# A third score bank, own places for the first batch, normalisation on ScalarE and the query's low part on GpSimd

## The chip, the cores and the metric

The kernel runs on one core of one Trainium2 chip. The metric is the device time of one execution in microseconds (us), as the median of several runs. The engines are TensorE (PE; its weight loads are the rows called PEld), VectorE (DVE), ScalarE (ACT), GpSimd (POOL) and SyncE (SP), which issues nearly all DMAs.

## What is computed

Two blocks of gated cross attention, each followed by a gated feed-forward part, over 8 batches of 512 rows of 512 numbers in float32:

```python
x = x + tanh(g_xattn[0]) * attention16(layernorm(x), ctx, bias b and a length mask)   # 16 heads of 32
x = x + tanh(g_ffn[0])   * tanh(layernorm(x) @ weight @ aux1 @ aux2 + bias)
x = x + tanh(g_xattn[1]) * attention8(layernorm(x), ctx, a bias and a key mask)       # 8 heads of 64
x = x + tanh(g_ffn[1])   * ffn(layernorm(x))      # fake-quantised gate, up and down weights, 1536 wide
```

Attention is `softmax(Q K^T / sqrt(dh) + bias) V`, with keys in the first and values in the second half of `ctx`. The last feed-forward part takes the maximum over the whole tensor several times, so it is a second program block behind the first. The change touches the first block only.

## The kernel before

**Phases and slots.** The first block runs 16 phases, one for each attention layer and batch: (layer 0, batch 0), (0, 1), (1, 0), and from then on (0, b), (1, b-1) alternately, and (1, 7) last. A phase has four groups of 128 channels and each group four slots, so a phase is 16 slots. The class `Plan` (lines 79 to 226) writes the order of all work by slot. `BASE` is a phase's first slot; `GAPS` puts 18 slots without scores ahead of phase 2 and ahead of the last phase. A slot is only a place in each engine's order: an empty slot takes no time.

**One slot.** TensorE makes the scores S (`scores`, L345; four heads of one matmul each in layer 0, two heads of two matmuls each in layer 1), from which VectorE takes the row maxima out of PSUM (`maximum`, L558). Six slots later it makes the turned scores ST with the maximum as two more rows (`turned_scores`, L361), ScalarE takes their exponent (`exponent`, L487), TensorE multiplies with the values (`values`, L377), and GpSimd adds the exponents in pairs of slots (`add`, L707) for the row sums. Its order in a slot (`pe_steps`) is S0, ST0, S1, ST1, the other S, then PV, then up to two "x jobs", then the two transposes `sumT` and `back` of a finished group.

**PSUM.** Of eight banks, 0 and 1 hold S, sumT and back in turn (`d_bank`), 2 to 5 are two pairs for ST (`pair`), 6 is for PV and 7 is `the_x_bank`. An x job (transposed maxima `maxT`, row sums `sums`, the transposed tiles `qT` and `fT`, the feed-forward product `f` in two halves of 256 columns, and the 16 `fold` jobs at the start that multiply the three weight matrices) goes to bank 7 from place 1 of a slot, or to a pair from place 0. A score may start once VectorE has read the score two before it.

**The chains of a tile.** For each tile of 128 rows VectorE makes mean and variance (`statistics`, L623), GpSimd the reciprocal root (`root`, L717 and L719), VectorE the normalised tile (`normalise`, L636). A query tile is then transposed (qT); ScalarE copies its high part to `cq` (L515), VectorE subtracts it to get the low part (`low_of_q`, L577), and SP stores both (`q_store`, L812). When all four tiles lie in DRAM, `q_rows` (L824) reads them back as rows. A feed-forward tile goes fT, f, tanh, `add_ffn` (L645), and then into the query chain of layer 1. The y tiles of layer 1 are normalised, measured (`y_size`, L651) and stored (L842, L844). Keys are loaded (`k_load`, L775), split on ScalarE (L531) and GpSimd (L724), stored and read back in rows (L796).

**The order of the queues.** Every engine works its list strictly in order and waits at semaphores. In a slot ScalarE does the exponents, then the value copy, then the x jobs; GpSimd its adds, roots and key parts as the plan lists them; VectorE the maxima, then `low_of_q`, then sumT and back, then statistics and norms.

**The start.** SP issues 15 small constant loads (L848 to L857), then the first four x tiles. VectorE prepares the masks before it takes the first tile. One pair of places `cq` and one `ck` serve all tiles and key groups. The three weight matrices (1 MB each, L869) are loaded just ahead of the first key rows.

Of the kernel before, what the change touches and what calls it, by code (L numbers as in the profile page):

```python
# [54 lines left out]
GAPS = 18, 18  # L55
# [21 lines left out]
class Plan:  # L77


    def __init__(self):  # L80
# [20 lines left out]
        self.chains(0)  # L101
        self.chains(1)
        for stage, i, half in ((st, i, half) for st in (0, 1) for i in range(C) for half in (0, 1)):
            self.claim_x(4 * stage, ("fold", stage, i, half))
# [21 lines left out]
    def query(self, slot, ph, t, kind):  # L126

        at = self.claim_dve(slot, "stats", kind, ph, t)
        self.put(self.pool, at + 1, "rstd", kind, ph, t)
        at = self.claim_dve(at + 1, "norm", kind, ph, t) + 1  # L130
        while any((k, 1) in self.x and self.x[k, 1][0] == "qT" for k in (at - 1, at + 1)) or (at, 1) in self.x:
            at += 1
        self.claim_x(at, ("qT", ph, t), (1,))
        self.put(self.sp, at + 1, "q_store", ph, t)
        return at + 1

    def chains(self, ph):
        layer, b = PHASES[ph]
        s = BASE[ph]
        if not layer:  # L140
            for g in range(G):
                at = s + 4 * g - 11
                self.put(self.sp, at, "k_load", b, g)
                self.put(self.act, at + 1, "k_high", b, g)
                self.put(self.pool, at + 2, "k_low", b, g)
                self.put(self.sp, at + 3, "k_store", b, g)
                self.put(self.sp, s + 4 * g - 6, "k_rows", b, g)
                self.put(self.sp, s + 4 * g - 4, "v_load", b, g)
            at = BASE[PHASE_OF[0, b - 1]] + 12 if b > 2 else 8 if b == 2 else s - 20 if b else s - 17
            for t in range(T):  # L150
                self.put(self.sp, at + (2 if b else 1) * t - 3, "x_load", "q0", b, t)
# [4 lines left out]
        end = s + 4 * (G - 1) + LAG_B + 7  # L156
# [4 lines left out]
        for t in range(T):  # L161
            at = self.claim_dve(end + 1 + t // 2, "stats", "y" if layer else "f", ph, t)
            self.put(self.pool, at + 1, "rstd", "y" if layer else "f", ph, t)
            at = self.claim_dve(at + 1, "norm", "y" if layer else "f", ph, t)
# [5 lines left out]
            for half in (0, 1):  # L170
                at = self.claim_x(at + (1 if half == 0 else 0), ("f", ph, t, half), (1, 0))
            f_end = at + (self.x.get((at, 0)) == ("f", ph, t, 1))
# [7 lines left out]
    def number(self):  # L180
# [3 lines left out]
        self.IN_PAIR = {what for (_, k), what in self.x.items() if k == 0}  # L184
        d, a, v, x = [], [], [], []
        for s in self.slots:
            for what in self.pe_steps(s):
                (d if what[0] in ("S", "sumT", "back") else a if what[0] == "ST" or what in self.IN_PAIR else
                 v if what[0] == "PV" else x).append(what)
        self.D, self.A, self.V, self.X = ({w: n for n, w in enumerate(k)} for k in (d, a, v, x))  # L190
# [6 lines left out]
        for kind in ("stats", "norm"):  # L197
            assert [w[1:] for w in self.NORM] == [w[1:] for w in count(self.dve, kind)]
# [3 lines left out]
        self.Q = {w: n for n, w in enumerate(w for w in self.X if w[0] == "qT")}  # L202
        self.LOAD = count(self.sp, "x_load")
        self.K = count(self.sp, "k_load")
# [22 lines left out]
def phase1(nc, sb, sem, dram, gates, psum, ident):  # L227

    plan = PLAN
    kT = sb("kT", [ROWS_BIAS, 2, H0, S], F32R)  # L230
# [21 lines left out]
    rstd = sb("rstd", [P, 4, 2], F32)  # L252
# [7 lines left out]
    w1t, w2 = p[:, 0, :, :], p[:, 1, :, :]  # L260
    w0t, mid = v[:, 1, :, :], o_sb[:, :, :]
    b_iota, b_row, b_mask = acc[0:8, 0, 0, :], acc[0:8, 0, 1, :], acc[0:8, 0, 2, :]
    b0_in, b1_in = acc[0:8, 0, 3, :], acc[0:8, 1, 3, :]
    b_ones, b_out = acc[0:8, 1, 0:2, :], p[0:8, 2, :, :]
# [5 lines left out]
    d_bank = lambda n: psum[:, n % 2, :]  # L270
    pair = lambda n: psum[:, 2 + 2 * (n % 2):4 + 2 * (n % 2), :]
    o_bank, the_x_bank = psum[:, 6, :], psum[:, 7, :]

    consts_in, weights_in, bias_in = sem("consts_in"), sem("weights_in"), sem("bias_in")
# [5 lines left out]
    x_full, x_act, q_low = sem("x_full"), sem("x_act"), sem("q_low")  # L280
# [4 lines left out]
    k_raw, k_out, q_out = sem("k_raw"), sem("k_out"), sem("q_out")  # L285
# [5 lines left out]
    N_CONSTS = 16 * 14  # L291
# [26 lines left out]

    def filled(eng, what):

        eng.wait_ge(*((a_full, plan.A[what] + 1) if what in plan.IN_PAIR else (x_full, plan.X[what] + 1)))

    def taken(eng, what):

        eng.wait_ge(*((a_free, plan.A[what] + 1) if what in plan.IN_PAIR else (x_act, plan.X[what] + 1)))
# [5 lines left out]
    def pe_program(pe):  # L331
        def scores(ph, g, j, h):
# [6 lines left out]
            if n >= 2:  # L339
                pe.wait_ge(d_free, n - 1)  # L340
# [40 lines left out]
        def x_job(what):  # L381
            kind, ph = what[0:2]
            full = a_full if what in plan.IN_PAIR else x_full
            if what in plan.IN_PAIR:
                n = plan.A[what]
                x_bank = pair(n)[:, 0, :]
                if n >= 2:
                    pe.wait_ge(a_free, n - 1)
            else:
                n = plan.X[what]  # L390
                x_bank = the_x_bank
                pe.wait_ge(x_act, n)
                lows = sum(plan.X[w] < n for w in plan.Q)
                if lows:
                    pe.wait_ge(q_low, lows)
# [24 lines left out]
            elif kind == "f":  # L420
                t, k = what[2:]
                taken(pe, ("fT", ph, t))
                if what == ("f", 0, 0, 0):
                    pe.wait_ge(f_row_in, 16)
                nc.tensor.matmul(x_bank[:, 0:256], ones2[32:34, :], rows[32:34, 256 * k:256 * k + 256], start=True, stop=False)
                for c in range(C):
                    done = nc.tensor.matmul(x_bank[:, 0:256], xnT[:, c, :], w_ffn[:, c, 256 * k:256 * k + 256],  # L427
                                            start=False, stop=(c == C - 1))
# [1307 lines left out]
```

## Time and profile before

| | |
|---|---|
| median of 3 runs | 2450.21 us (2446.21 to 2451.82) |
| the profiled execution | 2461.56 us, span 2459.8 us |
| mean granted TensorE clock | 0.942 |
| busy over the span | PE 2120.8 us (86%), DVE 1557.4 (63%), ACT 1134.5 (46%), POOL 855.7 (35%) |
| first score | at 62.15 us |
| first block ends, about | 1490 us into the span |

Busy times of TensorE are modelled ends of pipelined matmuls, so they hold short waits. An idle time in square brackets is the time before an instruction, with what ended it.

### The profile page before, as it was taken

What the parts mean: (1) busy time and instruction counts of PE and PEld (TensorE: products, weight loads), DVE (VectorE), ACT (ScalarE), POOL (GpSimd) and SP (SyncE); (2) the same over time, 40 slices, a digit from 0 to 9 for tenths busy, and PEclk for the clock granted to TensorE, in tenths of its full rate; (3) what the DMA queues carried; (4) which work ended last, traced back from release to release, by engine and by line L of the source; (5) the groups of instructions that cost most, each with busy time, mean ns of one, the idle gap of its engine ahead of it and who ended that gap; (6) DMA issues with size and microseconds to landing.
All of it is one profiled execution on the core that took longest, in us unless ns stands there. A gap on an engine that the chain in (4) does not pass through costs nothing. (4 is left out here: it accounts for less than half of the span.)

```text
span 2459.8 us, 28683 instructions
## 1 busy us (share of the span) xinstructions
PE 2120.8 (86%) x9951; PEld 1395.6 (57%) x9951; DVE 1557.4 (63%) x2376; ACT 1134.5 (46%) x1275; POOL 855.7 (35%) x682
## 2 busy tenths in 40 slices
PE   0799899999998998999999695999999989139999
PEld 0544454454454554544545353788888768028887
DVE  2567357667657567576675447677746679975554
ACT  1255334445444445445454231222237756875554
POOL 1155425545626535445455323111103347000000
PEclk9999999899999999999999886999999989569999
DMA  6762276466564654665651415456458856954442
GB/s 166 192 167 60 87 174 148 135 151 159 139 159 123 160 149 115 171 155 141 151 144 46 132 43 175 168 212 241 163 181 310 301 174 216 342 178 161 153 152 91
DMA packets 239026, 398.79 MB, mean 162 GB/s; under 512 B 20458, under 2 KB 108666, under 8 KB 238108
## 3 DMA queue, kind: packets, MB, share of 16 engines
q1 hardware_dynamic: 238884, 396.97, 55.5%
q8 instruction: 80, 1.31, 0.2%
q14 instruction: 62, 0.51, 0.1%
HBM read 242.92 MB, written 153.21 MB: 161 GB/s over the span
## 5 line engine op out<-in xcount | busy, mean ns | idle before, releaser
L558 DVE TENSOR_REDUCE nmax<-psum 128x1 f32<-128x512 f32 x768 | 509.1, 685 | 298.8 <-PE psum L345 296.1
L707 POOL TENSOR_TENSOR acc<-p 128x1024 f32<-128x1024 f32 x192 | 457.5, 2394 | 427.5 <-PE psum L407 214.3
L487 ACT ACTIVATE p<-psum,key_bias 128x1024 f32<-128x1024 f32 x384 | 418.5, 1113 | 311.9 <-PE psum L361 295.1
L345 PE MATMUL psum<-kT,qs 102*128 102x512 f32 (+1 forms) x1024 | 426.6, 466 | 131.5 <-DVE nmax L558 77.4
L345 PEld LDWEIGHTS psum<-kT,qs 102*128 102x128 f32 (+1 forms) x1024 | 191.1, 198 | 354.1 <-DVE nmax L558 211.1
L361 PE MATMUL psum<-qs,kT 98*128 98x512 f32 (+1 forms) x1024 | 313.2, 408 | 2.3 <-DMA qs<-rows 1.8
L377 PE MATMUL psum<-p,v 128*32 128x512 f32 (+1 forms) x1536 | 286.5, 642 | 0.4 <-ACT p L487 0.4
L1286 PE MATMUL psum<-x_hl,gate_hl 128*128 128x512 f32 x1152 | 273.9, 396 | 4.6 <-issue 4.6
L1286 PE MATMUL psum<-x_hl,w_hl 128*128 128x512 f32 x1152 | 265.9, 393 | 2.5 <-ACT ev L1358 2.5
L1333 PE MATMUL psum<-w_hl,o_hl 128*128 128x512 f32 x1152 | 263.7, 392 | 4.8 <-issue 4.8
L1333 PEld LDWEIGHTS psum<-w_hl,o_hl 128*128 128x128 f32 x1152 | 217.9, 189 | 50.4 <-issue 4.9
L1286 PEld LDWEIGHTS psum<-x_hl,w_hl 128*128 128x128 f32 x1152 | 217.2, 189 | 49.3 <-ACT ev L1358 2.7
L1286 PEld LDWEIGHTS psum<-x_hl,gate_hl 128*128 128x128 f32 x1152 | 217.4, 191 | 48.9 <-issue 4.8
L361 PEld LDWEIGHTS psum<-qs,kT 98*128 98x128 f32 (+1 forms) x1024 | 198.6, 196 | 49.4 <-DMA qs<-rows 3.9
L1358 ACT ACTIVATE ev<-psum 128x1024 f32<-128x1024 f32 x96 | 97.9, 1021 | 269.5 <-PE psum L1286 263.2
L1639 POOL TENSOR_SCALAR sig<-work 128x1024 uint16<-128x1024 f32 x96 | 129.4, 1356 | 187.8 <-ACT work L1378 169.6
L1599 DVE TENSOR_TENSOR o_hl<-uq,o_hl 128x1024 fp32r<-128x1024 int16 x48 | 58.8, 1225 | 128.2 <-ACT o_hl L1440 128.2
L427 PE MATMUL psum<-w_ffn,xnT 128*128 128x256 f32 x512 | 130.8, 399 | 0.0
L636 DVE TENSOR_SCALAR xn<-x,mv,rstd 128x512 f32<-128x512 f32 x128 | 106.3, 841 | 29.9 <-POOL rstd L719 29.1
L577 DVE TENSOR_TENSOR cq<-psum,cq 128x512 fp32r<-128x512 f32 x64 | 44.1, 689 | 109.4 <-ACT cq L515 109.4
L1378 ACT ACTIVATE work<-gate_q,numbers 128x1024 f32<-128x1024 int16 x96 | 106.7, 1143 | 13.9 <-POOL sig L1639 13.9
L1479 DVE TENSOR_REDUCE cols<-ev 128x1 f32<-128x1024 f32 x48 | 58.4, 1217 | 86.4 <-ACT ev L1358 86.4
(131 smaller groups left out, 2413.5 us busy)
## 6 DMA issues: line engine op xcount, KB each, us to landing
qs<-q_parts SPq DMA_DIRECT2D x192, 256.0 KB
raw_up<-up SPq DMA_DIRECT2D x90, 512.0 KB, 4.6
q_parts<-cq SPq DMA_DIRECT2D x128, 256.0 KB, 3.1
kT<-k_parts SPq DMA_DIRECT2D x96, 256.0 KB
gate<-ev SPq DMA_DIRECT2D x48, 512.0 KB, 3.6
work<-gate SPq DMA_DIRECT2D x48, 512.0 KB, 6.0
up<-ev SPq DMA_DIRECT2D x48, 512.0 KB, 3.1
x<-in_x SPq DMA_DIRECT2D x64, 256.0 KB, 4.2
```

The lines of the kernel that those rows point to most:

```text
L345: done = nc.tensor.matmul(d_bank(n), qs[0:K, g, k, P * j:P * j + P], kT[0:K, b % 2, 4 * g + k, :], start=(i == 0), stop=last)
L361: done = nc.tensor.matmul(pair(n)[:, i, :], kT[0:K, b % 2, 4 * g + k, P * kc:P * kc + P], qs[0:K, g, k, :], start=(m == 0), stop=last)
L377: done = nc.tensor.matmul(o_bank[w * h:w * h + w, :], v[:, b % 2, kc, P * g + w * h:P * g + w * h + w], p[:, n % P_RING, h, :], start=(kc ...
L427: done = nc.tensor.matmul(x_bank[:, 0:256], xnT[:, c, :], w_ffn[:, c, 256 * k:256 * k + 256], start=False, stop=(c == C - 1))
L487: nc.scalar.activation(p[:, m % P_RING, 2 * pr:2 * pr + 2, :], pair(n), ACT.Exp, bias=key_bias[:, layer, b, kc:kc + 1]).then_inc(a_free, 1)
L558: nc.vector.tensor_reduce(nmax[:, group(ph, g) % 2, col:col + 1], d_bank(n), AX.X, ALU.max).then_inc(d_free, 1)
L636: nc.vector.tensor_scalar(xn_tile(n), x_tile(x_key(kind, ph, t)), mv[:, n % 4, 0:1], rstd[:, n % 4, 1:2], ALU.subtract, ALU.mult).then_inc ...
L707: nc.gpsimd.tensor_tensor(acc[:, k, hs, :], p[:, m % P_RING, hs, :], p[:, (m + 1) % P_RING, hs, :], ALU.add).then_inc(acc_step, 1)
L1286: last = nc.tensor.matmul(place[:, half, :], weights[:, 2 * s + half, a, c, :], x_hl[:, par, b, c, :], start=(t == 0), stop=(t == len(term ...
L1333: last = nc.tensor.matmul(psum[:, 4 * (b % 2) + j, :], o_hl[:, z % 2, a, 512 * i + P * j:512 * i + P * j + P], down_hl[:, 2 * s + i, b_, : ...
L1378: nc.scalar.activation(sigmoid_place(q), gate_q[:, m, :], ACT.Sigmoid, scale=sc["gate_scale"][:, 0:1]).then_inc(sigmoid_done, 1)
L1639: nc.gpsimd.tensor_scalar(sig[:, q % SIGS, :], sigmoid_place(q), SIG, 1.0, ALU.mult, ALU.mult).then_inc(sig_done, 1)
```

## The change

- `GAPS` goes from 18 to 14 slots. The prepared constants come at slot -8, the weights are loaded at slot 0 and folded in slots 4 to 15. Phase 1's feed-forward chain starts four slots later.
- Bank 7 becomes a third score bank; a score waits for the score three before it. All x jobs use the pairs, and so wait for ScalarE two pair jobs back.
- `normalise` moves from VectorE to ScalarE as `Identity(x*rstd - mean*rstd)`. GpSimd's `root` grows from two to four small instructions to make the bias.
- For qT, ScalarE copies the bank twice (rounded, and in full) and frees it; `low_of_q` moves to GpSimd, behind the adds of the next slot. `q_store` is one slot later.
- `f` is one job of 512 columns and one tanh.
- In batch 0 the key groups and query tiles have places of their own in `ck`, `cq` and `p`; their key loads are issued by ScalarE at once. The first x loads stand ahead of the constants. The weights lie under the key rows of batch 1, which wait for the fold.

```diff
-GAPS = 18, 18
+GAPS = 14, 14
+FIRST_SLOT, PREP_SLOT, FOLD_SLOT, FOLD_END = -30, -8, 4, 15
...
         at = self.claim_dve(slot, "stats", kind, ph, t)
         self.put(self.pool, at + 1, "rstd", kind, ph, t)
-        at = self.claim_dve(at + 1, "norm", kind, ph, t) + 1
...
+        self.put(self.act, at + 1, "norm", kind, ph, t)
+        at += 2
...
+        self.claim_x(at, ("qT", ph, t), (1, 0))
+        self.put(self.pool, at + 1, "q_low", ph, t)
+        self.put(self.sp, at + 2, "q_store", ph, t)
...
-    d_bank = lambda n: psum[:, n % 2, :]
+    d_bank = lambda n: psum[:, (0, 1, 7)[n % 3], :]
...
-            if n >= 2:
-                pe.wait_ge(d_free, n - 1)
+            if n >= 3:
+                pe.wait_ge(d_free, n - 2)
...
+            n = plan.A[what]
+            x_bank = pair(n)[:, 0, :]
+            if n >= 2:
+                pe.wait_ge(a_free, n - 1)
...
+                nc.tensor.matmul(x_bank, ones2[32:34, :], rows[32:34, :], start=True, stop=False)
                 for c in range(C):
+                    done = nc.tensor.matmul(x_bank, xnT[:, c, :], w_ffn[:, c, :], start=False, stop=(c == C - 1))
...
             elif kind == "qT":
+                q_place_free(act, ph, what[2])
+                both = q_both(ph, what[2])
+                nc.scalar.activation(both[:, 0, :].bitcast(F32R), x_bank, ACT.Copy)
+                done = nc.scalar.activation(both[:, 1, :], x_bank, ACT.Copy)
...
+        def normalise(kind, ph, t):
+            n = norm_no(kind, ph, t)
+            act.wait_ge(rs_step, 4 * n + 4)
...
+            nc.scalar.activation(xn_tile(n), x_tile(x_key(kind, ph, t)), ACT.Identity, bias=rstd[:, n % 4, 2:3],
+                                 scale=rstd[:, n % 4, 1:2]).then_inc(xn_step, 1)
...
+        for g in range(G):
+            act.dma_start(k_both(0, g)[:, 1, :], dram["kt"][0, g]).then_inc(k_raw[g], 16)
...
+            nc.gpsimd.tensor_scalar(r[:, 2:3], mv[:, n % 4, 0:1], -1.0, 1.0, ALU.mult, ALU.mult).then_inc(rs_step, 1)
+            pool.wait_ge(rs_step, 4 * n + 2)
             nc.gpsimd.tensor_tensor(r[:, 1:2], r[:, 0:1], half[:, :], ALU.pow).then_inc(rs_step, 1)
+            pool.wait_ge(rs_step, 4 * n + 3)
+            nc.gpsimd.tensor_tensor(r[:, 2:3], r[:, 2:3], r[:, 1:2], ALU.mult).then_inc(rs_step, 1)
...
+        def low_of_q(ph, t):
+            taken(pool, ("qT", ph, t))
+            both = q_both(ph, t)
+            nc.gpsimd.tensor_tensor(both[:, 1, :].bitcast(F32R), both[:, 1, :], both[:, 0, :], ALU.subtract).then_inc(q_low, 1)
```

## Rows read from the trace of the kernel before

**Rows 1.** Busy time by stretch: PE, PEld, DVE, ACT, POOL, granted clock, DMA share, GB/s

```profile
0.00:62.00 62.00, 5.43 (x20) 3.58 (x20) 14.84 (x34) 7.51 (x12) 7.74 (x20) 1.00 0.62 167
62.00:110.00 48.00, 31.82 (x121) 23.53 (x122) 24.10 (x42) 8.49 (x16) 4.76 (x8) 0.96 0.76 196
250.00:327.00 77.00, 62.67 (x322) 40.65 (x320) 35.97 (x64) 26.00 (x42) 29.30 (x33) 0.93 0.37 104
1353.00:1420.00 67.00, 45.46 (x207) 26.22 (x204) 28.68 (x59) 17.09 (x26) 20.59 (x24) 0.82 0.48 132
110.00:1340.00 1230.00, 1131.86 (x5554) 613.46 (x5553) 796.51 (x1438) 572.27 (x701) 611.81 (x479) 0.96 0.56 139
```

**Rows 2.** What PE waited for, 110 to 1340 us: total, times, longest

```profile
PE psum L345 <- DVE nmax L558: 62.0, 72, 2.8
```

**Rows 3.** What the weight loads waited for, 110 to 1340 us: total, times, longest

```profile
PEld psum L345 <- DVE nmax L558: 182.8, 235, 3.1
```

**Rows 4.** Order of time: a layer-0 slot and two layer-1 slots without x jobs

```profile
915.15 0.50 PE L345 MATMUL psum<-kT,qs 102*128 102x512 f32 x1 [0.18 <-DVE rinv L589]
...
917.84 0.19 PEld L345 LDWEIGHTS psum<-kT,qs 102*128 102x128 f32 x1 [0.86 <-DVE nmax L558]
...
919.87 0.50 PE L345 MATMUL psum<-kT,qs 102*128 102x512 f32 x1
...
1438.53 0.73 PE L345 MATMUL psum<-kT,qs 96*128 96x512 f32 x2
...
1441.60 0.73 PE L345 MATMUL psum<-kT,qs 96*128 96x512 f32 x2
```

**Rows 5.** Groups of VectorE instructions, 110 to 1340 us

```profile
L636 DVE TENSOR_SCALAR xn<-x,mv,rstd 128x512 f32<-128x512 f32 x106 | 94.5, 903 | 12.4 <-POOL rstd L719 11.9 <-issue 0.3
...
L577 DVE TENSOR_TENSOR cq<-psum,cq 128x512 fp32r<-128x512 f32 x52 | 35.8, 689 | 80.2 <-ACT cq L515 80.2
```

**Rows 6.** The line of the norms: shortest, median and longest duration in ns

```profile
L636 DVE TENSOR_SCALAR xn<-x,mv,rstd x128: 533/542/2664, 18.5 to 1495.2; 128x512 f32<-128x512 f32 x128
```

**Rows 7.** Groups of ScalarE and GpSimd instructions, 110 to 1340 us

```profile
L515 ACT ACTIVATE cq<-psum 128x512 fp32r<-128x512 f32 x52 | 31.0, 597 | 49.7 <-PE psum L414 43.7 <-DMA q_parts<-cq 5.6
...
L531 ACT ACTIVATE ck<-ck 128x512 fp32r<-128x512 f32 x28 | 17.4, 623 | 0.0
...
L707 POOL TENSOR_TENSOR acc<-p 128x1024 f32<-128x1024 f32 x179 | 426.8, 2395 | 342.5 <-PE psum L407 188.7 <-ACT p L487 153.8
...
L719 POOL TENSOR_TENSOR rstd<-rstd,half 128x1 f32<-128x1 f32 x108 | 60.3, 559 | 9.0
L724 POOL TENSOR_TENSOR ck<-ck 128x512 fp32r<-128x512 f32 x28 | 35.8, 1277 | 88.5 <-ACT ck L531 88.5
```

**Rows 8.** What ScalarE waited for, 110 to 1340 us: total, times, longest

```profile
ACT p L487 <- POOL acc L707: 13.7, 7, 2.4
```

**Rows 9.** The start in order of time: first statistics, a query copy, first scores

```profile
16.52 0.69 DVE L623 BATCH_NORM_STATS2 stat<-x 128x6 f32<-128x512 f32 x1
...
25.00 0.60 ACT L515 ACTIVATE cq<-psum 128x512 fp32r<-128x512 f32 x1 [4.06 <-DMA q_parts<-cq]
...
62.15 1.22 PE L345 MATMUL psum<-kT,qs 102*128 102x512 f32 x2 [17.14 <-DMA qs<-q_pick]
```

**Rows 10.** DMA issues, KB each, median us to landing: 30 to 62 us, then whole run

```profile
v<-in_w0t SPq DMA_DIRECT2D x1, 1024.0 KB, 11.8
...
q_parts<-cq SPq DMA_DIRECT2D x128, 256.0 KB, 3.1
```

**Rows 11.** Ahead of the last phase, in order of time

```profile
1390.77 5.55 SPq L812 DMA_DIRECT2D q_parts<-cq  x4
...
1404.67 1.39 SPq L824 DMA_DIRECT2D qs<-q_parts  x3
...
1411.70 10.16 PE L345 MATMUL psum<-kT,qs 96*128 96x512 f32 x20 [18.34 <-DMA qs<-q_pick]
```

**Rows 12.** ScalarE's table load in the first block

```profile
L534 ACT ACT_TABLE_LOAD x1 | 1.3, 1283 | 0.7 <-PEq L1707 0.7
```

More of the change, by code:

```diff
@@ L101, in __init__ @@
         self.chains(0)
+        self.put(self.sp, FOLD_SLOT - 4, "weights")
         self.chains(1)
-        for stage, i, half in ((st, i, half) for st in (0, 1) for i in range(C) for half in (0, 1)):
-            self.claim_x(4 * stage, ("fold", stage, i, half))
+        at = FOLD_SLOT - 1
+        for stage in (0, 1):
+            at = max([self.claim_x(at + 1, ("fold", stage, i, half)) for i in range(C) for half in (0, 1)])
+        assert at <= FOLD_END
         for ph in range(2, NP):
@@ L155, in chains @@
             self.put(self.sp, s + 4 * g - 5, "q_rows", ph, g)
-        end = s + 4 * (G - 1) + LAG_B + 7
+            if not layer:
+                self.put(self.sp, s + 4 * g - 5, "k_bias", b, g)
+        end = s + 4 * (G - 1) + LAG_B + 7 + 4 * (ph == 1)
         for t in range(T):
@@ L163, in chains @@
             self.put(self.pool, at + 1, "rstd", "y" if layer else "f", ph, t)
-            at = self.claim_dve(at + 1, "norm", "y" if layer else "f", ph, t)
+            at += 1
+            self.put(self.act, at, "norm", "y" if layer else "f", ph, t)
             if layer:
@@ L485, in exponent @@
                 act.wait_ge(acc_step, plan.ADD["add", was[0], was[1], was[2] // 2, min(pr, heads_of(was[0]) // 2 - 1)] + 1)
+            elif m == 0 and pr == 0:
+                for k in range(1, 4):
+                    act.wait_ge(k_out[k], 32)
+                    act.wait_ge(q_out[k], 32)
             layer, b = PHASES[ph]
@@ L550, in act_program @@
             for what in plan.act.get(s, []):
-                high_of_k(*what[1:])
+                (normalise if what[0] == "norm" else high_of_k)(*what[1:])
     def dve_program(dve):
@@ L683, in dve_program @@
                     split_max(*a[0:2])
-            for k in (0, 1):
-                if (s, k) in plan.x and plan.x[s, k][0] == "qT":
-                    low_of_q(*plan.x[s, k][1:])
             for what in plan.d.get(s, []):
@@ L746, in pool_program @@
                     low_of_k(*what[1:])
+                elif what[0] == "q_low":
+                    low_of_q(*what[1:])
                 else:
@@ L859, in sp_program, with weights @@
+        def weights():
+            for out, name in ((w1t, "w1t"), (w2, "L0_ffn_aux_weight2"), (w0t, "w0t")):
+                sp.dma_start(out, dram[name].rearrange("(c p) d -> p c d", p=P)).then_inc(weights_in, 16)
         for s in plan.slots:
             for what in plan.sp.get(s, []):
[L861 to L869 removed]
```

307 lines of the change are left out of this document (149 added, 158 removed).

## The prediction

> **What bounds the kernel now.** I read the busy times by stretch first. The change is in the first block, some 1490 of 2460 us. From 110 to 1340 us TensorE is busy 1131.9 of 1230 us, so 98 us stand idle at most by this view; VectorE is at 65%, GpSimd at 50%, ScalarE at 47% [rows 1]. TensorE is the bound there, and only its waits can be won. Three other stretches are poorer: from 0 to 62 it is busy 5.4 us, from 62 to 110 31.8 of 48, from 250 to 327 (ahead of phase 2) 62.7 of 77, and from 1353 to 1420 (ahead of the last phase) 45.5 of 67 with the granted clock at 0.82 [rows 1].
>
> Next the waits. TensorE's idle time from 110 to 1340 is mostly scores held until VectorE has read an older bank: 62.0 us in 72 waits, the longest 2.8 [rows 2]. Its weight loads, which carry the wait and come ahead of the matmuls, stood 182.8 us on the same thing [rows 3]. The truth lies between the two, since a matmul's modelled end covers part of the wait, and part of a weight load's wait lies under a running matmul.
>
> Two slots settle it. A layer-1 slot with no x job goes from 1438.53 to 1441.60, 3.07 us, for eight score matmuls and one PV; a layer-0 slot has the same eight matmuls and one PV and took from 915.15 to 919.87, 4.72 us, with waits such as 0.86 us on the maxima [rows 4]. So such a slot loses up to 1.65 us to VectorE's lateness. Two reasons for it are in VectorE's list: it stands 80.2 us behind ScalarE's query copy before `low_of_q`, and its norms take 903 ns on average [rows 5] against a median of 542, the longest 2664 [rows 6], which is about the length of one GpSimd add, 2395 [rows 7].
>
> A rule of the Trainium skill fits that last pair: "SBUF — State Buffer", section "SBUF: two separate sides", says that VectorE in a two-port mode and GpSimd take turns at one shared port pair, each holding it for a whole instruction. By it the norm on ScalarE is free of GpSimd's adds; by the rows alone the same work is simply gone from VectorE. The sum below is the same by both.
>
> **The third score bank and a relieved VectorE.** VectorE loses the norms, 94.5 us, `low_of_q`, 35.8 us, and the 80.2 us wait [rows 5], 210 us of 1230. What remains is some 640 us, a 52% load, with one more bank of slack. I take nearly all score waits as gone. Bounds: 62 us [rows 2] and 183 us [rows 3]. I take 95: half of the weight loads' wait, because a short idle gap before a score also stands where the change of instruction costs it anyway, and because it is near the 98 us that TensorE idles in all [rows 1].
>
> **What is added.** (a) x jobs in the pairs. Each qT now holds a pair for two ScalarE copies, 2 x 0.60 us [rows 7]. Ahead of the turned score that needs the same pair again, TensorE has a score and often another transpose job, roughly 0.5 to 1 us. So a qT costs 0 to 0.7 us; with 0.3 for 52 of them, 15 us (bounds 0 and 36). Other x jobs hold a pair for one copy, which that cover hides; `f` sits in one bank with the same columns in all, and I put it at nothing.
>
> (b) ScalarE. 106 norms at about 0.62 us, the nearest row being the 128x512 copy from SBUF, 623 ns, and 52 more copies at 0.60 [rows 7]: 66 + 31 = 97 us, so ScalarE goes from 572 to about 670 of then some 1180 us, 57%. That lies beside TensorE as long as the exponents are in time. But a norm waits in ScalarE's queue for `rstd`, and behind it stand the next slot's exponents, for which the turned scores and PV wait. VectorE waited only 11.9 us for the same thing [rows 5], late in its slot; `root` now has two more small instructions, each at most 0.56 us [rows 7]. I expect ScalarE to wait 40 to 100 us, most of it while it would have idled; to TensorE 15 us (bounds 0 and 80).
>
> (c) GpSimd. 52 low parts at 1.28 us, the row of the key's low part, and two more small ones for each of 108 roots at most 0.56: 66 + up to 120, I take 50 for the latter. So 612 + 116 = 728 of 1180 us, 62%. Its adds free the three places of `p`; ScalarE waited for them only 13.7 us in all [rows 8]. Later adds, and a single `cq` pair that is free only after two copies, an add of 2.4 us, the low part and a store of 3.1 us to land [rows 10], about 9 us where tiles come two slots (9 to 10 us) apart: 15 us (bounds 0 and 70).
>
> Together the steady stretch gains 95 - 45 = 50 us (bounds: +120 and -70).
>
> **The start.** The first statistics are at 16.52 us, behind the constants and mask preparation [rows 9]. With the x loads ahead they wait for one transfer of 256 KB, for which the nearest row has 3.1 us to landing [rows 10], so they can begin at about 5: 11 us. Between tiles ScalarE waited for the stores from `cq`, 4.06 us in the row shown [rows 9], which is one of three alike; own places take away 12 and the longer way over root, two copies and GpSimd gives back 4: 8 us. The 3 MB of weights, the last of which needed 11.8 us to land [rows 10], stood ahead of the first rows, whose wait was 17.14 us [rows 9]: 8 us. The first scores thus come at 35 instead of 62.15. From 62 to 110 TensorE idled 16 us [rows 1], mostly on maxima that VectorE could not take while it stood behind the query copies; the fold and its 3 MB still come there, so I take 9 of the 16. Start: 36 us (bounds 20 and 48).
>
> **The two gaps.** Ahead of phase 2 TensorE idled 14 us of 77 [rows 1]. The chain that fills the gap is now a slot or two shorter in places, and its ScalarE and GpSimd steps longer: 6 us (bounds -5 and 12). Ahead of the last phase the stores of the last query tiles were issued by 1396.3 and need 3.1 to land, but the rows were fetched at 1404.67, behind the y stores in SP's queue [rows 10, 11]. With 14 slots of gap that fetch stands ahead of the y stores: 5 us. The one-job `f` brings the last qT some slots earlier: another 5. 10 us of the 18.34 that the first scores waited [rows 11] (bounds 3 and 16). The second block is the same code and stays.
>
> **Sum.** 36 + 6 + 10 + 50 = 102 us off the profiled execution's 2461.6 us: 2359.6. The median of the runs is 11.4 us below that execution, so 2348 us.
>
> **The rivals.**
>
> *The waits are gone and little comes back.* ScalarE at 57% and GpSimd at 62% are in time, and the 45 us of new waits stay under 10: 2348 - 40 = 2308 us. For it speaks that neither waited for the other by more than a few microseconds; against it, that both get 100 us more work, in order and with waits on each other.
>
> *The steady stretch gains nothing.* The new waits on ScalarE eat the 50 us, and only start and gaps remain: 2398 us. For it: the norm now heads a queue that feeds TensorE directly, where before it headed VectorE's.
>
> *Slower: GpSimd's queue becomes the clock.* In a layer-0 slot an add of 2.4 us is followed by root, low part and x adds; the norm waits for it, behind the norm the exponents, behind them turned scores. It decides where a slot's GpSimd work passes the slot's 4.7 us [rows 4]: 2.4 + 1.3 + 1.3 is 5.0, reached in slots with both a root and a low part. If that held up TensorE by 1.5 us in each of the 108 roots' slots, 162 us, against 95 + 52 gained: 2461.6 + 15 - 11.4 = 2465 us. Against it: such slots are at most a third of all and POOL idles 38%.
>
> *A table load for each norm.* ScalarE has one load of 1283 ns in the first block [rows 12]; if Identity lay in another table than Exp and Copy, each of 128 norms would bring up to two, 328 us, and the kernel would take about 2650. I give it 1%. The Trainium skill, "ScalarE: Activation LUTs", section "Table sets: the hidden batching unit", says that identity is in every set, and by that there is none; no row here has an Identity.
>
> *It does not do what it says.* If scores were held by something other than the free bank, the third bank would move nothing; the rows name VectorE for 235 waits [rows 3], so this is small.
>
> **How the numbers follow.** Forecast 48%, fuller gain 18%, nothing in the steady stretch 24%, no change overall 3%, slower 7% (table load included). The range leaves out the slow end and the best tenth: 2295 to 2405. A measurement here tells about 0.2%, 5 us, from no change. Faster 0.90, same 0.03, slower 0.07.
>
> **What would show it.** First scores at 33 to 38 us; the score line's waits on the maxima below 20 us from 110 to 1340; VectorE near 50% load in the steady stretch; a norm of about 0.62 us on ScalarE and no second table load; a new wait of ScalarE on `rstd` of 40 to 100 us; some waits of TensorE on ScalarE behind qT, each below 1 us; the fetch of the last phase's rows ahead of the y stores and that wait near 8 us. It is wrong if TensorE's new waits on ScalarE pass 80 us, if the norm's ScalarE time is far from 0.62, or if the weights' load at slot 0 holds the second group's rows by more than 10 us.

## The result, and the profile after

The changed kernel takes 2409.90 us, median of 4 runs (2407.01 to 2410.96), beside 2451.02 us for the kernel before in the same comparison: a ratio of 0.9828 (95% interval 0.9812 to 0.9844). It is faster by 41 us. The forecast of 2348 us and its range, 2295 to 2405, are both missed on the high side, though its sign was right.

The profiled execution spans 2407.7 us (before 2459.8), at a granted clock of 0.945 (before 0.942). The busy times over the span:

```profile
PE 2070.9 (86%) x9663; PEld 1342.0 (56%) x9663; DVE 1434.2 (60%) x2184; ACT 1241.8 (52%) x1435; POOL 980.1 (41%) x1002
```

**By stretch**, the view of [rows 1] (PE, PEld, DVE, ACT, POOL, granted clock, DMA share, GB/s). The gap ahead of phase 2 now lies at 235 to 304, the one ahead of the last phase at 1309 to 1372:

```profile
0.00:40.00 40.00, 5.46 (x20) 3.58 (x20) 11.27 (x24) 14.46 (x24) 19.15 (x37) 1.00 0.61 172
40.00:80.00 40.00, 12.86 (x27) 6.87 (x27) 13.13 (x26) 3.80 (x6) 5.79 (x14) 1.00 0.99 265
110.00:1340.00 1230.00, 1121.96 (x5454) 584.90 (x5454) 690.44 (x1295) 674.63 (x857) 722.52 (x758) 0.97 0.57 138
235.00:304.00 69.00, 48.73 (x229) 22.36 (x221) 18.24 (x39) 28.72 (x39) 37.34 (x47) 0.84 0.38 98
...
1309.00:1372.00 63.00, 43.22 (x171) 22.37 (x163) 21.99 (x44) 23.34 (x33) 28.25 (x44) 0.84 0.46 130
```

The load moved as planned: from 110 to 1340 VectorE falls from 797 to 690 us, ScalarE rises from 572 to 675, GpSimd from 612 to 723. TensorE's clock is unchanged there (0.97 for 0.96). The second line is the surprise: from 40 to 80 us TensorE is busy for 12.86 us and the DMA engines for 0.99 of the time.

**Where the 52 us of the two profiled executions lie.** I read the start of VectorE's split of the maxima (the cast into `mx`) for the first group of each phase in both traces and took differences. Before, then after: phase 0 94.34 and 79.07; phase 1 180.47 and 172.37; phase 3 385.09 and 379.64; phase 14 1300.64 and 1257.52; phase 15 1420.55 and 1372.13.

| stretch | before | after | change | predicted |
|---|---|---|---|---|
| start to phase 1 | 180.5 | 172.4 | -8 | -36 |
| phase 1 to 3, with the gap | 204.6 | 207.3 | +3 | -6 for the gap alone |
| phase 3 to 14 | 915.6 | 877.9 | -38 | -50 for 110 to 1340, some -37 of it here |
| phase 14 to 15, the last gap | 119.9 | 114.6 | -5 | -10 |
| all behind | 1039.3 | 1035.6 | -4 | 0 |

Spread evenly, the other 13 us of the forecast's -50 belong to the rows around the third, so those miss by somewhat more than they show.

Between phases 3 and 14 the six layer-0 phases are shorter (phase 5: 90.1 to 78.6 us; together 521 to 466) and the five layer-1 phases longer (phase 4: 79.0 to 82.2; together 394 to 412). So the steady gain is 55 us in one kind of phase less 18 us in the other; no run separates what the layer-1 phases lost. The same stretch, from the first group of phase 3 to that of phase 14, before and after (columns as above):

```profile
385.09:1300.64 915.55, 846.43 (x4138) 454.52 (x4140) 608.83 (x1115) 429.78 (x522) 461.92 (x366) 0.97 0.58 146
...
379.64:1257.52 877.88, 805.26 (x3956) 419.69 (x3952) 528.80 (x990) 496.81 (x626) 541.51 (x574) 0.97 0.62 153
```

TensorE's idle time, the length less its busy time, did not fall: 69.1 us before, 72.6 after. The 38 us came out of its busy time, whose modelled ends hold short waits. Idle time by this view was no measure of what there was to win.

The table holds 50 of the 62 us that the forecast missed. The other 12 are the conversion. The profiled execution before was 11.4 us above the median, and I subtracted that; the one after, 2409.46, sat 0.4 below its own. Against the comparison's median of before, 2451.02, the profile stood 10.5 too high, so of the 52 us between the two traces some 11 are scatter between executions, and a row of the table is good to some microseconds only.

**What TensorE waited for**, 110 to 1340 us (total, times, longest), the view of [rows 2, 3]:

```profile
PEld psum L373 <- DVE nmax L602: 114.8, 114, 2.0
...
PE psum L373 <- DVE nmax L602: 37.1, 37, 1.7
...
PEld psum L389 <- ACT cq L540: 32.9, 22, 4.0
...
PE psum L389 <- ACT cq L540: 25.5, 16, 3.5
...
PE psum L426 <- POOL acc L731: 8.9, 6, 5.4
```

The score's waits on the maxima (line 373, before 345) went from 62.0 to 37.1 us, and from 235 to 114 waits of the weight loads (182.8 to 114.8 us). They are not gone. The third and fourth lines are new: the turned scores behind a qT job wait for the second ScalarE copy, up to 3.5 us.

**The start**, in order of time. TensorE, then the DMA issues on SyncE, then ScalarE:

```profile
42.78 1.62 PE L373 MATMUL psum<-kT,qs 102*128 102x512 f32 x3 [6.87 <-DMA kT<-k_bias]
...
75.00 1.09 PE L433 MATMUL psum<-ident,xn 128*128 128x128 f32 x4 [21.00 <-ACT xn L563]
...
52.16 3.01 SPq L905 DMA_DIRECT2D spare<-in_w0t  x1
55.21 6.74 SPq L853 DMA_DIRECT2D q_parts<-cq  x2
...
70.14 0.60 ACT L539 ACTIVATE cq<-psum 128x512 fp32r<-128x512 f32 x1 [23.55 <-DMA q_parts<-cq]
```

The first score is at 42.8 us (before 62.15), but after twelve of them TensorE stands idle for 21.0 us. The chain, read backwards: the qT of batch 1 waits for a norm; ScalarE's norm stands behind its copy into `cq`; the copy waits 23.55 us for the tile before to be stored out of `cq`. Those two stores of 256 KB were issued from 55.21 on, behind the weights, and needed 11.9 us by the median, where such a store needs 3.1 over the whole run:

```profile
q_parts<-cq SPq DMA_DIRECT2D x2, 256.0 KB, 11.9
```

So the start comes 19 us earlier, and then stops.

**The two gaps.** Ahead of phase 2, GpSimd's last add holds the row sums, the last query store is issued at 273, and the first scores wait 11.7 us for their rows. Ahead of the last phase (SyncE, then TensorE) the fetch of the rows now stands ahead of the y stores, as forecast, and the wait is 10.87 us where [rows 11] has 18.34:

```profile
1354.07 1.27 SPq L866 DMA_DIRECT2D qs<-q_parts  x3
1355.39 0.34 SPq L867 DMA_DIRECT2D qs<-q_pick  x1
1355.77 0.35 SPq L884 DMA_DIRECT2D x_mid<-x  x1
...
1360.73 2.93 PE L373 MATMUL psum<-kT,qs 96*128 96x512 f32 x6 [10.87 <-DMA qs<-q_pick]
```

**The moved work.** The line of the norm: shortest, median and longest duration in ns, then what ScalarE waited for ahead of it (us, times):

```profile
L563 ACT ACTIVATE xn<-x,rstd x128: 793/812/825, 10.8 to 1447.6; 128x512 f32<-128x512 f32 x128
...
  POOL rstd L746: 93.2, 46
```

GpSimd's low part, from the page's costliest groups:

```profile
L756 POOL TENSOR_TENSOR cq<-cq 128x512 fp32r<-128x512 f32 x61 | 77.9, 1278 | 91.8 <-ACT cq L540 91.7
```

The low part takes 1.28 us, as taken from the key's. A norm takes 0.81 us, not 0.62, but never more than 0.825, where VectorE's had a median of 542 ns and a longest of 2664 [rows 6].

### The profile page after: what moved, and what is told of

Its sections match the earlier page's. It is cut to its first block and busy times, and to the rows that moved or that the text cites. A ratio compares the mean times of both kernels' runs of the same rounds, so it can differ in the third digit from the quotient of the medians.

```text
span 2407.7 us, 28397 instructions
## 1 busy us (share of the span) xinstructions
PE 2070.9 (86%) x9663; PEld 1342.0 (56%) x9663; DVE 1434.2 (60%) x2184; ACT 1241.8 (52%) x1435; POOL 980.1 (41%) x1002
## 3 DMA queue, kind: packets, MB, share of 16 engines
q8 instruction: 78, 1.28, 0.2%
## 5 line engine op out<-in xcount | busy, mean ns | idle before, releaser
L602 DVE TENSOR_REDUCE nmax<-psum 128x1 f32<-128x512 f32 x768 | 500.8, 685 | 390.1 <-PE psum L373 388.3
L510 ACT ACTIVATE p<-psum,key_bias 128x1024 f32<-128x1024 f32 x384 | 414.5, 1112 | 176.1 <-PE psum L389 161.1
L373 PE MATMUL psum<-kT,qs 102*128 102x512 f32 (+1 forms) x1024 | 393.2, 448 | 76.7 <-DVE nmax L602 42.9
L389 PE MATMUL psum<-qs,kT 98*128 98x512 f32 (+1 forms) x1024 | 315.6, 410 | 43.2 <-ACT cq L540 25.5
L389 PEld LDWEIGHTS psum<-qs,kT 98*128 98x128 f32 (+1 forms) x1024 | 190.8, 194 | 109.8 <-ACT cq L540 32.9
L563 ACT ACTIVATE xn<-x,rstd 128x512 f32<-128x512 f32 x128 | 102.4, 809 | 104.7 <-POOL rstd L746 93.2
L445 PE MATMUL psum<-w_ffn,xnT 128*128 128x512 f32 x256 | 123.3, 626 | 0.0
L756 POOL TENSOR_TENSOR cq<-cq 128x512 fp32r<-128x512 f32 x61 | 77.9, 1278 | 91.8 <-ACT cq L540 91.7
```

The lines of the kernel that those rows point to most:

```text
L373: done = nc.tensor.matmul(d_bank(n), qs[0:K, g, k, P * j:P * j + P], kT[0:K, b % 2, 4 * g + k, :], start=(i == 0), stop=last)
L389: done = nc.tensor.matmul(pair(n)[:, i, :], kT[0:K, b % 2, 4 * g + k, P * kc:P * kc + P], qs[0:K, g, k, :], start=(m == 0), stop=last)
L445: done = nc.tensor.matmul(x_bank, xnT[:, c, :], w_ffn[:, c, :], start=False, stop=(c == C - 1))
L510: nc.scalar.activation(p[:, m % P_RING, 2 * pr:2 * pr + 2, :], pair(n), ACT.Exp, bias=key_bias[:, layer, b, kc:kc + 1]).then_inc(a_free, 1)
L563: nc.scalar.activation(xn_tile(n), x_tile(x_key(kind, ph, t)), ACT.Identity, bias=rstd[:, n % 4, 2:3], scale=rstd[:, n % 4, 1:2]).then_inc ...
L602: nc.vector.tensor_reduce(nmax[:, group(ph, g) % 2, col:col + 1], d_bank(n), AX.X, ALU.max).then_inc(d_free, 1)
```

## The experiments

### Two banks again, and each move undone

Theory: the third bank and VectorE's relief are the steady gain, and the moved work costs little. Rival: the moves are paid for by new waits, and one of them could be left out.

**e5, two score banks.** The x jobs stay in the pairs.

```diff
-    d_bank = lambda n: psum[:, (0, 1, 7)[n % 3], :]
+    d_bank = lambda n: psum[:, n % 2, :]
...
-            if n >= 3:
-                pe.wait_ge(d_free, n - 2)
+            if n >= 2:
+                pe.wait_ge(d_free, n - 1)
```

> The changed kernel with two score banks again; all else, the x jobs in the pairs too, stays. Theory P (the prediction's sum): the third bank carries most of the steady gain, so without it the score line's waits on the maxima, 117 us of weight loads from 72 to 1288, go back above 170 and the time rises by 40 to 80 us, to 2450 to 2490. Rival R (with the norms and low parts off VectorE it is in time, and two banks would do): 2405 to 2420 us.

2464.01 us (2457.51 to 2469.82), ratio 1.0043 (1.0026 to 1.0060). The third bank is worth 0.0215 of the time, 53 us, with the rest in place. Without it the whole change is a loss. The waits, 110 to 1340 us:

```profile
PEld psum L373 <- DVE nmax L602: 169.8, 217, 2.3
...
PE psum L373 <- DVE nmax L602: 48.2, 63, 1.8
...
PE psum L389 <- ACT cq L540: 19.8, 12, 3.1
```

VectorE is relieved here (680.8 us busy from 110 to 1340, before 796.5), yet the weight loads' wait is 169.8 us against 182.8 before. With two banks, relieving VectorE takes little off this wait.

**e6, the norm back on VectorE**, behind the split and the finished group's work, with the root in two instructions. It keeps the changed kernel's slots, where the kernel before reserved a VectorE slot for each norm, so it is not quite the old plan.

```diff
-        self.put(self.act, at + 1, "norm", kind, ph, t)
+        self.put(self.dve_norm, at + 1, "norm", kind, ph, t)
```

> The changed kernel with the norms back on VectorE, in the same slots, and GpSimd's root with two instructions again. Theory P: the norms in ScalarE's queue cost about 15 us and relieve VectorE of 95; with three banks VectorE's delays no longer reach TensorE, so the time stays within 10 us of 2410. Rival S (ScalarE's 93 us of waiting for the root are what eats the gain): 2385 to 2400. Rival R (the relief of VectorE is the gain): 2420 to 2440.

2431.71 us, ratio 0.9911 (0.9877 to 0.9945): in this plan the norm's move is worth 20 us.

**e7, the low part back on VectorE**, from the pair, with one copy on ScalarE; a pair then waits for VectorE as well.

```diff
-                nc.scalar.activation(both[:, 0, :].bitcast(F32R), x_bank, ACT.Copy)
-                done = nc.scalar.activation(both[:, 1, :], x_bank, ACT.Copy)
+                done = nc.scalar.activation(both[:, 0, :].bitcast(F32R), x_bank, ACT.Copy)
```

> The changed kernel with the query's low part back on VectorE, read from the pair, with one ScalarE copy; the pair is then free only after VectorE. Theory P: the second copy and the GpSimd op cost about 25 us, VectorE's wait behind the copy (80 us before) is mostly covered by the third bank: 2395 to 2405 us. Rival R: VectorE's wait returns and holds both the scores and the pair: 2420 to 2440.

2453.60 us, ratio 1.0004 (0.9985 to 1.0024): this move is worth 43 us. The pair, now held until VectorE has read it, explains little of that: TensorE waits 33.6 us for it, but at the same place the changed kernel waits 25.5 us for the second ScalarE copy, so only some 8 are new. The waits on the maxima rise too, from 37.1 to 51.5:

```profile
PE psum L379 <- DVE nmax L609: 51.5, 47, 2.2
...
PE psum L396 <- DVE cq L628: 33.6, 22, 4.0
```

**e8, both back on VectorE**, the edits of e6 and e7 together.

> Norms and low parts both back on VectorE, only the third bank, the pairs and the new plan left. Theory P: VectorE at some 65% again, delays mostly covered by three banks: 2390 to 2415 us. Rival R: 2440 to 2460, no better than the kernel before apart from the start. Rival S: 2375 to 2390, both parts of the move were a loss.

2472.03 us, ratio 1.0078 (1.0051 to 1.0105). Both moves together are worth 0.0250, 61 us, about the sum of the single ones. Neither should be left out, so the rival falls.

The way to that loss is only in part by waits. The weight loads' wait on the maxima from 110 to 1340 is 161.1 us here (114.8 in the changed kernel), but the granted clock is 0.92 (0.97). Between phases 3 and 14 this run is 53 us longer (931.0 to 877.9), of which 13 are idle time of TensorE. In that stretch the trace has TensorE busy for 137.5 us at the lower of its two levels (1.2 GHz), and for 46.4 us in the changed kernel. Two rows of this run, ahead of and behind a rise of the clock at 1078.9:

```profile
1072.51 1.19 PE L397 MATMUL psum<-qs,kT 98*128 98x512 f32 x2 [2.12 <-DVE cq L614]
...
1079.00 0.62 PE L397 MATMUL psum<-qs,kT 98*128 98x512 f32 x2
```

The same two matmuls take 1.19 and 0.62 us, so as an estimate up to half of the 91 us more at the lower level, 46 us, is the clock's. In e6, with 98.3 us at the lower level, the same estimate gives up to 26 us, more than the 16 by which that stretch is longer; in e7 (91.1 us) it gives up to 22 of 36. What the moves are worth is measured; how it divides between waits and clock is not separated.

**e12, the x jobs back in bank 7**, on top of e5: two banks, both moves, the new start.

```diff
+            if what in plan.IN_PAIR:
+                n = plan.A[what]
+                x_bank = pair(n)[:, 0, :]
+                if n >= 2:
+                    pe.wait_ge(a_free, n - 1)
+            else:
+                x_bank = the_x_bank
+                if plan.X[what]:
+                    pe.wait_ge(x_act, plan.X[what])
```

> On top of e5 (two score banks, 2464.0 us, 1.0043): the x jobs of place 1 go back to bank 7, as in the kernel before; both moves and the new start stay. It tells what sharing the pairs costs. Theory (a pair held by an x job delays the turned scores, and this is the larger part of the price that the third bank has to earn back): at 15 us, the prediction's term, this run takes 2449 us (ratio 0.998); at 40 us 2424 us (0.988). Rival (sharing costs nothing and the two moves themselves do not pay without a third bank): 2460 to 2466 us, ratio 1.003 to 1.005. A third way (the moves pay here what they do with three banks, 62 us, and the pairs cost about as much): 2410 us or less, ratio 0.982.

2440.55 us (2430.56 to 2446.34), ratio 0.9956 (0.9937 to 0.9975). Sharing the pairs costs 0.0087, 21 us, known to some 6. The prediction's 15 was near it, the third way falls. Its rows agree on the place: the turned scores' wait behind the query copies goes from 19.8 us in e5 to 3.3, while the scores' wait is as in e5.

```profile
PEld psum L377 <- DVE nmax L612: 172.2, 220, 2.3
...
PE psum L377 <- DVE nmax L612: 53.6, 68, 1.8
...
PE psum L393 <- ACT cq L550: 3.3, 8, 0.7
```

This orders the change: new start, plan and both moves -0.0044 (11 us), pairs shared +0.0087 (21 us), third bank -0.0215 (53 us). Of the first 11 us, known to about 5, the start accounts for some 7 (first groups of phases 0 and 1 at 76.66 and 173.40 us, nearly the changed kernel's). So with two banks and the x jobs in a bank of their own, the moves have little left to be worth, though no run undoes them there; with three banks and shared pairs they are worth 61 us. The third bank is no gain by itself either: e8, which has it and the sharing but not the moves, is 19 us slower than the kernel before.

For each wait of a weight load on the maxima I then looked in the traces at what VectorE had done ahead of the read that ended it. Either VectorE had itself stood waiting for a score, with nothing but maxima since (the trip TensorE to VectorE and back), or it came from other work (the split, a finished group, a norm or statistics). Sums in us from 110 to 1340, for two banks and then three:

| kernel | wait in all | the trip | behind other work |
|---|---|---|---|
| before | 182.8 | 70 | 113 |
| e12, both moves | 172.2 | 70 | 102 |
| after, both moves | 114.8 | 32 | 83 |
| e8, no moves | 161.1 | 21 | 140 |

The trip's part goes with the banks and not with the moves. The other part is VectorE's lateness; it is the larger in every row, and the moves take 11 us off it with two banks and 57 with three.

### The start

Theory, from the chain above: the store that held everything stood behind 3 MB of weights in the queue. Rival: the DMA engines are full from 40 to 80 us, and the order changes little. Each row: first group of phase 0, of phase 1, in us.

| kernel | phase 0 | phase 1 | median us | ratio (95%) |
|---|---|---|---|---|
| after | 79.07 | 172.37 | 2409.90 | 0.9828 (0.9812 to 0.9844) |
| e1, store first | 69.24 | 170.01 | 2410.70 | 0.9828 (0.9801 to 0.9854) |
| e2, weights early | 69.39 | 162.51 | 2401.30 | 0.9795 (0.9769 to 0.9821) |
| e3, own places | 61.53 | 175.57 | 2412.93 | 0.9839 (0.9816 to 0.9863) |
| e4, e2 and e3 | 61.33 | 167.13 | 2407.99 | 0.9812 (0.9790 to 0.9834) |
| e11, bias early, on e2 | 71.82 | 165.97 | 2405.67 | 0.9815 (0.9799 to 0.9832) |

**e1, the store ahead of the weights.**

```diff
-        self.put(self.sp, FOLD_SLOT - 4, "weights")
         self.chains(1)
+        self.put(self.sp, FOLD_SLOT - 4, "weights")
```

> The changed kernel with one order swapped on SyncE: in slot 0 the store of batch 1's first query tile is issued ahead of the three weight loads, not behind them. My theory: the start gained 8 us instead of 36 because this store was issued only at 55.2 us behind 3 MB of weights, and the next query copy waited 23.5 us for it in the one cq place, with TensorE idle for 21. By it the wait falls to a few us for this tile, but the next two stores still stand behind the weights: 8 to 18 us less than the changed kernel, so 2392 to 2402 us. Rival A (TensorE would wait for the rows of group 1 anyway, whose DMAs are as late): within 4 us of 2410.

Nothing gained overall. Phase 0's first group comes 10 us earlier and phase 1's 2 us: what was won ahead of the weights was lost behind them.

**e2, the weights right behind the constants**, at `FIRST_SLOT`, when the queues are emptier (share 0.61 up to 40 us).

```diff
-        self.put(self.sp, FOLD_SLOT - 4, "weights")
...
             if s == FIRST_SLOT:
                 constants()
+                weights()
```

> The changed kernel with the three weight loads issued right behind the constants, at about 10 us, and not at slot 0. Theory (the weights stand in the way of batch 1's query stores): the 3 MB now lie in the first 40 us, where the queue has room; 21 us of idle TensorE near 54 to 75 us shrink to under 5, first scores 0 to 6 us later than 42.8: 2388 to 2398 us. Rival B (the start is bound by DMA volume, whatever the order): first scores come 9 to 12 us later and the total stays within 4 us of 2410. Rival A: also within 4.

The median is 9 us below the changed kernel's, and phase 1's first group is 10 us earlier. The intervals of the two ratios overlap (0.9769 to 0.9821 and 0.9812 to 0.9844), so by the medians alone it is likely, not certain; e9, the same start with another plan behind it, repeats it with an interval of its own below. Its stretches up to 80 us (columns as above):

```profile
0.00:40.00 40.00, 5.47 (x20) 3.58 (x20) 12.22 (x24) 14.47 (x24) 19.64 (x37) 1.00 0.85 251
40.00:80.00 40.00, 21.14 (x57) 13.03 (x57) 17.48 (x32) 6.53 (x11) 7.22 (x15) 1.00 0.89 204
```

The DMA share ahead of 40 us rises from 0.61 to 0.85, the one behind it falls from 0.99 to 0.89, and TensorE is busy for 21.1 us where it was 12.9. Three megabytes at the 265 GB/s of the full stretch are some 12 us; some 10 came back.

**e3 and e4, own places for the query tiles of batch 1**, so that no copy waits for a store.

```diff
     def q_both(ph, t):
+        if ph == 1 and t:
+            return (acc[:, 0, 2:4, :], mid[:, 0:2, :], mid[:, 2:4, :])[t - 1]
```

> The changed kernel with places of their own for the query tiles 1 to 3 of batch 1 too, the weights left at slot 0. Theory (one cq place couples the tiles to the stores): ScalarE no longer waits for a store, TensorE's 21 us wait goes: 2388 to 2400 us. If it is the DMA volume of the weights that delays the rows of group 1 (rival A), the wait only changes its name, from the query copy to the rows of q and k: within 4 us of 2410.

> Early weights and own places for batch 1 together. Theory: the second adds to the first only where the first leaves a store wait, so 0 to 6 us below the better of the two. Rival B (volume): no better than either alone.

In e3 phase 0's first group is 17.5 us earlier and phase 1's 3.2 us later. The first wait is gone; the places are also the fold's, which now waits for those stores (19.9 us of TensorE up to 200 us), and the volume is the same. e4 does not beat e2, and its phase 1 is 4.6 us later than e2's. The store's wait was the symptom.

**e11, the mask rows earlier**, on top of e2, where the first score was shown waiting 6.13 us for `kT<-k_bias`.

```diff
+        self.put(self.sp, PREP_SLOT, "k_bias", None, 0)
         self.chains(0)
...
+            if s == PREP_SLOT - 5:
+                prepare()
             if s == PREP_SLOT:
-                prepare()
+                act.wait_ge(prep, 14)
```

> On top of e2: ScalarE makes its part of the mask rows five slots earlier, and SP stages the mask rows in DRAM ahead of the last query store instead of behind the first rows. In e2 the first score, at 41.88 us, waited for just this (kT<-k_bias, 6.13 us). Theory (from there to 80 us the DMA queues are full, so the start is set by volume): first score at 35 to 38 us, but the first group of phase 0 ends at 67 to 70 as in e2 (69.39), total 2399 to 2403. Rival (the chain to the first score sets the start): all moves by 4 to 6 us, group 0 at 64 to 65, total 2395 to 2397.

The mask rows were ready in DRAM earlier, and the last key transfer was issued at 34.38 us instead of 39.18; yet the first score came at 44.95 instead of 41.88. Nothing moved forward, though my number for the first score (35 to 38) was wrong too. This is the TensorE row, behind the issue on SyncE:

```profile
34.38 0.29 SPq L844 DMA_DIRECT2D kT<-k_bias  x1
...
44.95 1.62 PE L373 MATMUL psum<-kT,qs 102*128 102x512 f32 x3 [5.89 <-DMA kT<-k_bias]
```

The releaser named is this transfer, 10.6 us after its issue; in e2 the one issued 4.8 us later was in within 2.7 us. Which transfer held it I can't say. What the five runs show together is that e2's edit, the one that takes volume out of the stretch from 40 to 80 us, is the only one that moves phase 1 forward by more than 3 us. That the engines are limited there by volume, rather than by something else that early weights relieve, is the reading that fits; no run changed the volume by itself.

### The gap ahead of phase 2

Phase 1 to phase 3 took 204.6 us before and 207.3 after, with four empty slots fewer. Both kernels here stand on e2 (205.0 us, 2401.30 us).

**e9, phase 1's chain at its old place**, and **e10, 18 empty slots as well**.

```diff
-        end = s + 4 * (G - 1) + LAG_B + 7 + 4 * (ph == 1)
+        end = s + 4 * (G - 1) + LAG_B + 7
```

> On top of e2 (2401.3 us): the feed-forward chain of phase 1 stands four slots earlier again, 14 empty slots kept. Theory (the gap of phase 2 gained nothing because this chain was moved out of it into phase 2, where it holds engines that scores need): the stretch from the first group of phase 1 to that of phase 3, 205.0 us in e2, falls by 4 to 8 us, and TensorE is busier between 235 and 300; total 2393 to 2398. Rival (that stretch is set by the chain of phase 0 and by the DMA round trip of the query rows of phase 2, so where phase 1's chain stands is indifferent): 203 to 207, total 2399 to 2404.

2400.32 us (2397.05 to 2403.64), ratio 0.9788 (0.9770 to 0.9805); phases 1 to 3 take 206.7 us. Where that chain stands is indifferent, my theory falls. As a version, e9 is below both kernels, and its interval lies clear of the changed kernel's (0.9812 to 0.9844).

```diff
-GAPS = 14, 14
+GAPS = 18, 14
```

> On top of e2: 18 empty slots ahead of phase 2 and the chain of phase 1 at its old place, as in the kernel before (the last gap stays at 14). Theory (shorter gap and later chain only moved work to and fro): phase 1 to phase 3 takes 203 to 207 us, as in e2 and in before (204.6), total 2399 to 2404. Rival (the shorter gap did save, and the new chain over GpSimd and ScalarE ate it): 208 to 214 us, total 2405 to 2411.

2407.43 us, ratio 0.9815 (0.9792 to 0.9837); phases 1 to 3 take 215.1 us, 8.4 more than in e9. So the shorter gap does save about 8 us, and the rest of the change took them back, for the total went from 204.6 to 206.7. The forecast's 6 us of saving was right for the gap by itself. What took them: the chain through the gap now goes over GpSimd and ScalarE (in the changed kernel TensorE waits 5.44 us for GpSimd's last add; the 17.3 us that one norm waits for its root end at 299.9, behind the first scores at 294.3, and do not hold those), and the granted clock from 235 to 304 is 0.84, where [rows 1] has 0.93 for 250 to 327. How the 10 us divide between them is not separated.

## Why the prediction was wrong

**The start failed: -36 forecast, -8 measured.** Its first half held in part: the first score came at 42.8 us, not 35, so 19 us earlier than before and not 27. The step that failed is the one behind it, where I took 9 us off the idle time between 62 and 110 and left the start's gain standing to the end: of the 19 us, 8 were left at phase 1. The earlier start moved the same transfers, 3 MB of weights among them, into 40 to 80 us, and there they fill the DMA engines (share 0.99). I had the sign of it in hand: the DMA share of 0.62 and 0.76 in [rows 1] is a mean with an idle beginning in it, and packing the same bytes into fewer microseconds had to bring it near one. I had even named the weights' load at slot 0 as a way to be wrong, above 10 us. The idle stretch was 21. e2, with the weights out of that stretch, gives back 10 of the 28 us missed. The 8 us by which the first score came behind 35 are not traced to a cause: it waited 6.87 us for the mask rows in `kT`, but readying those earlier (e11) moved nothing forward.

**The gap ahead of phase 2: -6 forecast, +3 measured.** The shorter gap saves 8 (e10 against e9); the new chain and the lower clock in it cost about 10. I had allowed that its ScalarE and GpSimd steps get "longer", without a number of their own. The 3 us of loss lie inside its bounds (5 of loss to 12 of gain).

**The steady stretch: -50 forecast for 1230 us, -38 measured for 915**, which as a rate is the forecast. But the terms behind it were not as told. "Nearly all score waits as gone" failed: 62.0 us became 37.1, not below 20. One reason I gave for its 95 us, that it is near the 98 us that TensorE idles, failed as well: idle time did not fall at all. "VectorE's lateness" as the cause failed in part. e12 relieves VectorE, keeps two banks, and its score waits are 53.6 and 172.2 us against 62.0 and 182.8 before. Some 70 us of the weight loads' wait are the trip of a score to VectorE and back, which relief leaves as it was and the third bank cuts to 32; and the lateness proper, 113 us before, falls by 11 in e12 and by 30 in the changed kernel. The term counted on bank and relief as one sum; the runs show no clear gain of either without the other. That the total fits is partly luck: 95 us was too much for a bank and relief that gave some 57 (53 and 4), and the three costs, 45 us together, were smaller: sharing the pairs 21 (forecast 15), and for the other two TensorE's matmuls waited 8.9 us for GpSimd's adds and 7.8 for ScalarE's exponents. A slip in the working made VectorE look better than its rows: 94.5 and 35.8 off 796.5 leave 666 us, not "some 640", and 690.4 were measured, a load of 56% and not 52.

**The last gap: -10 forecast, -5 measured**, though the wait for the rows alone fell by 7.5 (18.34 to 10.87). The mechanism held, the fetch stands ahead of the y stores; the size of the whole was half.

**The conversion: 11.4 us subtracted, 0 found.** Here the profiled execution was slower than its fellows by chance; the change's saving had to be taken from the median, and the uncertainty of such a sample belonged in the range.

**The rivals.** "The steady stretch gains nothing", 2398 us, was nearest in time and wrong in mechanism, since that stretch gained what was forecast. GpSimd's queue did not set the pace: TensorE waited 8.9 us for its adds. ScalarE waited 93.2 us for `rstd` in the whole block, 47.2 of them from 110 to 1340, inside the 40 to 100 forecast. There is one table load in the first block still, 1.28 us, so the rule of the Trainium skill ("ScalarE: Activation LUTs", "Table sets: the hidden batching unit") that identity is in every set agrees with this trace. The norm's 0.62 us was 0.81, 20 us more of ScalarE from 110 to 1340, and no run shows what that cost: the row I took was a copy without scale and bias from columns. The waits of TensorE behind a qT, forecast below 1 us each, ran to 3.5. The same page of the Trainium skill, "What ACT_TABLE_LOAD costs", states 186 ns plus 0.833 ns an element and 93 ns for each operand taken from a column, 799 ns by my estimate, and the 809 measured agree.

## What to carry to other kernels

Before a stretch is packed closer, add up the bytes that it will then carry and divide by its new length: a DMA share of 0.6 to 0.8 over a stretch with an idle beginning has no room for half of its time to go. A wait of one engine on another through two buffers holds two things, the round trip and the other's lateness; look in the trace at what the other engine did just before it freed the buffer. Here the buffer and the relief paid only together, so each has to be undone by itself before either is called the gain. Look at the granted clock of such runs too, as it can carry a part of the difference. And subtract a saving from the median, not from one execution.

## What the hardware showed that I had not expected

- From 40 to 80 us the 16 DMA engines are busy 0.99 of the time at 265 GB/s, and two 256 KB stores, of a kind that lands in 3.1 us by the median, need 11.9. Elsewhere in the same kernel a slice of the span moved 339 GB/s, so a share of one is no fixed rate.
- A 128x512 float32 instruction on ScalarE with scale and bias from two columns takes 809 ns on average, a copy of the same size 628: 181 ns more.
- The norm on ScalarE stays within 793 to 825 ns in 128 instances, beside GpSimd's adds of 2.4 us; on VectorE the same work ran up to 2664 ns. The Trainium skill ("SBUF — State Buffer", "SBUF: two separate sides") says that ScalarE never waits for the port pair that VectorE and GpSimd share, and the trace agrees.
- The granted clock from 110 to 1340 did not follow the sum of the score waits. The weight loads waited 172.2 us in e12 at a clock of 0.97 and 114.8 in the changed kernel at the same 0.97, but 137.6 and 138.5 in e6 and e7 at 0.94 and 161.1 in e8 at 0.92. At 1072 us of e8 the clock fell to the lower level while TensorE stood 2.12 us for a low part on VectorE. What lowers it was not tried.
